# An attention kernel on eight cores: a third filling bank taken from the output of P times V, and part of the key sums and the normalising product moved to GpSimd

**Trace summary.** How to read it: one execution, slowest core, us unless ns; L and a number is a source line. 1 busy time by engine, 2 the same in 40 slices (tenths; PEclk the granted TensorE clock), 3 DMA queues, 4 the chain that set the end, 5 groups by cost and what they waited for, 6 DMA issues and landing times.

```text
span 2877.1 us, 40868 instructions; the slowest of 8 cores (2834.1 to 2877.1 us)
## 1 busy us (share of the span) xinstructions
PE 2416.4 (84%) x15080; PEld 1011.4 (35%) x15080; DVE 1851.2 (64%) x1709; ACT 1030.6 (36%) x1262; POOL 123.9 (4%) x108
## 2 busy tenths in 40 slices
PE   3898889986986899889899888868788767999996
PEld 1333334332332333334343333323333323444342
DVE  3215566877896889944568688869878834243343
ACT  3223344444453445433344444433333222222221
POOL 0000000000000000000000000010100111010111
PEclk8778999998998999999999999989998888999998
DMA  7445363254323322052521522162221144010111
GB/s 213 133 139 182 107 199 120 92 169 135 111 85 130 108 88 75 17 178 74 184 85 63 161 71 89 42 182 92 85 77 48 37 134 119 1 45 15 59 59 44
DMA packets 214753, 291.13 MB, mean 101 GB/s; under 512 B 108448, under 2 KB 154656, under 8 KB 211488
## 3 DMA queue, kind: packets, MB, share of 16 engines
q1 hardware_dynamic: 214560, 288.52, 32.0%
HBM read 196.21 MB, written 92.27 MB: 100 GB/s over the span
## 4 chain that ended last, share of the span: by engine, by line
PE 54%; DVE 18%; issue 13%; DMA 7%; ACT 6%; POOL 2%; SPq 1%; DVEq 0%; ACTq 0%; POOLq 0%
PE F L717 10%; PE F L718 9%; PE F L719 9%; PE O L855 8%; PE S L831 7%; DVE wsum L1150 5%; DVE r L1074 3%; DVE arB L1161 3%; ACT arB L1034 3%; PE S L717 2%; PE S L719 2%; PE S L718 2%; DMA stg<-qkv_wT 2%; DMA arA<-x_scr 2%; DVE arA L1061 1%
## 5 line engine op out<-in xcount | busy, mean ns | idle before, releaser
L1034 ACT ACTIVATE arB<-S,mneg 128x1024 f32<-128x1024 f32 (+6 forms) x640 | 585.7, 962 | 821.9 <-PE S L831 463.7
L717 PE MATMUL F<-arA 128*128 128x512 bf16 x1600 | 646.9, 404 | 276.3 <-DVE arA L1143 127.5
L718 PE MATMUL F<-arA 128*128 128x512 bf16 x1600 | 644.2, 403 | 0.0
L719 PE MATMUL F<-arA 128*128 128x512 bf16 x1600 | 642.4, 401 | 0.0
L1161 DVE TENSOR_TENSOR arB<-arB 128x2048 bf16<-128x2048 f32 x192 | 440.4, 2295 | 157.2 <-ACT arB L1034 157.1
L855 PE MATMUL O<-arB 128*64 128x512 bf16 (+7 forms) x3840 | 432.4, 360 | 30.9 <-DVE arB L1161 22.7
L831 PE MATMUL S<-arB 64*128 64x512 bf16 (+7 forms) x3840 | 417.8, 349 | 17.4 <-DMA arB<-vs_scr 9.1
L1150 DVE TENSOR_TENSOR wsum<-wsum,arB 128x2048 f32<-128x2048 f32 x168 | 383.5, 2282 | 0.0
L717 PEld LDWEIGHTS F<-arA 128*128 128x128 bf16 x1600 | 162.0, 101 | 553.9 <-issue 428.4
L855 PEld LDWEIGHTS O<-arB 128*64 128x64 bf16 x3840 | 188.3, 111 | 280.7 <-issue 184.1
L831 PEld LDWEIGHTS S<-arB 64*128 64x128 bf16 x3840 | 151.5, 96 | 261.0 <-issue 157.3
(11 more groups left out here) (79 smaller groups left out, 1549.8 us busy)
## 6 DMA issues: line engine op xcount, KB each, us to landing
arB<-ks_scr SPq DMA_DIRECT2D x80, 512.0 KB, 4.9
arB<-vs_scr SPq DMA_DIRECT2D x80, 512.0 KB, 6.3
xs_scr<-arA SPq DMA_DIRECT2D x12, 2048.0 KB, 13.3
arA<-xs_scr SPq DMA_DIRECT2D x12, 2048.0 KB, 9.4
stg<-x_fullT SPq DMA_DIRECT2D x32, 512.0 KB, 5.6
ks_scr<-arA SPq DMA_DIRECT2D x64, 256.0 KB, 2.5
vs_scr<-arA SPq DMA_DIRECT2D x64, 256.0 KB, 3.2
stg<-qkv_wT SPq DMA_DIRECT2D x24, 512.0 KB, 5.2
```

The lines of the kernel that those rows point to most:

```text
L717: e.matmul(out, lh, rh, start=start, stop=False)
L718: e.matmul(out, lh, rl, start=False, stop=False)
L719: return e.matmul(out, ll, rh, start=False, stop=stop)
L1034: e.activation(out=self.p32[G % 2][:, par, :, q0:512], in_=self.S[par][:, :, q0:512], func=AF.Exp, bias=self.mneg[:, u:u + 1], scale=0.125 ...
```

**Old kernel.**

| | us |
|---|---|
| runs of the kernel, median (lowest to highest) | 2858.19 (2857.81 to 2958.77) |
| profiled execution | 2878.61 |
| its span on the slowest core, core 4 | 2877.1 |
| spans of the eight cores in it | 2834.1 to 2877.1 |
| busy in the span: TensorE | 2416.4 (84%) |
| VectorE | 1851.2 (64%) |
| ScalarE | 1030.6 (36%) |
| GpSimd | 123.9 (4%) |

**Reference program.**

```python
qkv = jnp.einsum('btc,oc->bto', data, qkv_w) + qkv_b
att = jnp.einsum('bhqd,bhkd->bhqk', q, k) * scale
att = jnp.where(causal[None, None, :, :], att, -jnp.inf)
att = jax.nn.softmax(att, axis=-1)
out = jnp.einsum('bhqk,bhkd->bhqd', att, v)
x = _layernorm(x + (jnp.einsum('btc,oc->bto', out, out_w) + out_b))
H = gelu((x @ U1) @ V1 + b1)
x = _layernorm(x + (H @ U2) @ V2 + b2)
```

**Patch.** Three things are changed.

1. **Banks.** `O[1]` becomes a third filling bank; `open`, `fbank` and `pe_give` go by `NF = 3`. All units use `O[0]`. A new item "oc" stands behind a unit's last product: ScalarE copies `O[0]` to `t32`, and the next unit's first product waits for it (`a_oc` in place of `v_t32`).
2. **Key sums.** The sum is an item of its own, "s", which stands right behind "p" (the low half) in the list, so VectorE's order is kept, except that both low halves of a diagonal group now stand ahead of its two sums. Of the full groups those with an odd number, but for the unit's last full group, are summed by GpSimd into `tot` (`pool_s`): two adds of 128x1024, the first group of a unit one add. That is 1, 3 and 5 groups in a unit with g = 1, 2 and 3. VectorE sums the others into `wsum` and adds its two halves to `tot` at the end, two adds in place of one. `act_exp` waits for GpSimd's sum where the group before last was one of these.
3. **Normalising.** VectorE takes only the reciprocal, into `s32`; GpSimd multiplies `t32` by it in place (`g_div`), and n4 waits for that.

The core of the diff:

```diff
+NF = 3
...
-        while b >= 2 and b - 2 not in self.closed:
+        while b >= NF and b - NF not in self.closed:
...
+    def pooled(self, u, i):
+        return i % 2 == 1 and i < 4 * self.units[u][1] - 1
...
             self.put("p", G)
-            if i == 4 * g + 3:
-                self.put("n1", u)
+            self.summed = G
+            self.sum_up()
...
         if i == 4 * g + 3:
+            self.put("oc", u)
             self.after(1, "n2", u)
...
+        self.F = [...F{i}... for i in range(2)] + self.O[1:]
...
-        if i == 0 and u >= 2:
-            e.wait_ge(s["v_t32"], u - 1)
+        if i == 0 and u >= 1:
+            e.wait_ge(s["a_oc"], u)
...
+            elif kind == "oc":
+                e.wait_ge(s["t_pv"], w.first[k + 1])
+                if k > 0:
+                    e.wait_ge(s["v_n5"], k)
+                e.activation(out=self.t32, in_=self.O[0], func=AF.Copy, bias=0.0,
+                             scale=1.0).then_inc(s["a_oc"], 1)
             elif kind == "n4":
-                e.wait_ge(s["v_t32"], k + 1)
+                e.wait_ge(s["g_div"], k + 1)
...
-            if w.sums[G - 2]:
+            if w.pooled(*w.groups[G - 2]):
+                e.wait_ge(s["g_sum"], w.psums[G - 2])
+            elif w.sums[G - 2]:
                 e.wait_ge(s["v_sum"], w.sums[G - 2])
...
+            elif kind == "n3":
+                e.wait_ge(s["t_bank"], self.tno[k])
+                if k > 0:
+                    e.wait_ge(s["g_div"], k)
+                e.reciprocal(self.s32, self.fbank(k)).then_inc(s["v_bank"], 1)
...
+            if i == 4 * g - 1:
+                e.wait_ge(s["g_sum"], w.psums[G])
+                self.add(e, tot, tot, self.wsum[:, 0])
+                self.add(e, tot, tot, self.wsum[:, 1])
...
+    def pool_s(self, e, G):
+        w, s = self.w, self.s
+        u, i = w.groups[G]
+        tot, p = self.tot[u % 2], self.p32[G % 2]
+        e.wait_ge(s["a_exp"], 2 * G + 2)
+        if i == 1:
+            if u >= 2:
+                e.wait_ge(s["t_bank"], self.tno[u - 2])
+            e.tensor_tensor(tot, p[:, 0], p[:, 1], ALU.add).then_inc(s["g_sum"], 1)
+            return
+        for par in range(2):
+            e.wait_ge(s["g_sum"], w.psums[G] - 2 + par)
+            e.tensor_tensor(tot, tot, p[:, par], ALU.add).then_inc(s["g_sum"], 1)
...
+            elif kind == "n3":
+                e.wait_ge(s["v_bank"], self.gno[k])
+                e.wait_ge(s["a_oc"], k + 1)
+                e.tensor_tensor(self.t32, self.t32, self.s32, ALU.mult).then_inc(s["g_div"], 1)
```

More of the change, by code:

```diff
@@ L43, in __init__ @@
                 n += 1 if g == 0 and i == 0 else 2
+            elif self.pooled(u, i):
+                m += 1 if i == 1 else 2
             elif i > 0:
@@ L311, in merge, with sum_up @@
             self.step()
+    def sum_up(self):
+        if self.summed is None:
+            return
+        self.put("s", self.summed)
+        u, i = self.groups[self.summed]
+        if i == 4 * self.units[u][1] + 3:
+            self.put("n1", u)
+        self.summed = None
     def value(self, G):
@@ L485, in __init__ @@
         self.O = [self.nc.alloc_psum_tensor(f"O{i}", [128, 512], F32).ap() for i in range(2)]
[L486 removed]
+        self.F = [self.nc.alloc_psum_tensor(f"F{i}", [128, 512], F32).ap() for i in range(2)] + self.O[1:]
         self.opened = []
@@ L1176, in dve_p, with dve_s @@
                             self.ph[b][:, par, :, q0:512], ALU.subtract).then_inc(s["v_pl"], 1)
+    def dve_s(self, e, G):
+        w, s = self.w, self.s
+        u, i = w.groups[G]
+        g = w.units[u][1]
+        b = G % 2
+        tot = self.tot[u % 2]
+        if i < 4 * g:
+            if i > 0 and not w.pooled(u, i):
+                if i == 2:
+                    e.wait_ge(s["a_w"], self.aw_no[u])
+                ws = self.wsum.rearrange("p s h q -> p (s h q)")
+                self.add(e, ws, ws, self.p32f[b])
+            if i == 4 * g - 1:
+                e.wait_ge(s["g_sum"], w.psums[G])
+                self.add(e, tot, tot, self.wsum[:, 0])
+                self.add(e, tot, tot, self.wsum[:, 1])
+            return
+        for par in range(2):
+            q0 = 64 * (2 * i + par - 8 * g)
             if g == 0 and i == 0:
@@ L1264, in pool @@
                 e.tensor_tensor(self.xo, self.xo, self.rowb, ALU.add).then_inc(s["g_xo"], 1)
+            elif kind == "s" and w.pooled(*w.groups[k]):
+                self.pool_s(e, k)
+            elif kind == "n3":
+                e.wait_ge(s["v_bank"], self.gno[k])
+                e.wait_ge(s["a_oc"], k + 1)
+                e.tensor_tensor(self.t32, self.t32, self.s32, ALU.mult).then_inc(s["g_div"], 1)
             elif kind == "ln":
```

43 lines of the change are left out of this document (14 added, 29 removed).

**Effect.** The kernel now needs 4.1% less time.

The changed kernel takes 2744.15 us in the median of 10 runs, the kernel before 2863.51 us in 10 runs beside them. The ratio is 0.9591, 95% interval 0.9566 to 0.9616: faster by 117 us (110 to 124), where the forecast was 79 us on the profiled execution. In some executions the cores of one die or of both show a lower granted clock and take some per cent longer; ratios, and the times worked out from them, leave these out.

What follows compares the result with a forecast made beforehand. No engine is full; engines wait for each other, TensorE 241.7 us for banks. -166 + 72 + 7 + 8 = -79 us on 2878.6 gives 2799.6 us, 2780 us against the three runs' median; range 2690 to 2895 us.

Steps and rivals of the forecast that it cites:

- the bank's term: TensorE's waits for a bank: third bank removes two thirds of 241.7 us, 161, plus 5 in the prologue, -166 us.
- the product's term: Normalising product on GpSimd: hand-overs cost 8 us, 32 products leaving VectorE save 22 us.
- the sums' term: Key sums on GpSimd: adds take turns with VectorE's differences and sums, 1.8 us more per full pair, +72 us.
- output bank, copy: Single output bank of P times V with ScalarE's copy: costs nothing, 24 us in all without cover.
- joins +29: Joining the exact sum's halves on VectorE: two adds in place of one, 24 x 1.2 = 29 us more.
- TensorE's waits of this kind: Sign of being right: waits before filling tiles, sums and squares fall from 241.7 us to under 100 us.
- The 5 us for the first projection: Prologue, with 37.3 us of bank waits beside 19.9 us for split data: 5 us gained, as loads set the pace.
- The split by stage: Price of GpSimd's sums before joins: 58 us in stages 2, 3 and 6, 14 us in stage 7.
- the third rival: Long units: exponentials wait for GpSimd's second add, a pair takes 14.1 us; +70 us, 2928 us, chance 0.15.
- The first: Bank waits go almost wholly, 242 + 5 us, at the same cost: -160 us, 2699 us; chance 0.17.
- The second: Offload gives nothing: a pooled pair takes 12.6 us, 164 us eat the bank's 166 us; 2856 us, chance 0.20.
- The sign by stages: Stages 0, 1, 4 and 5 gain 40 us or more together, stage 3 about nothing.

Runs made afterwards that it cites:

- e10: Changed kernel with all key sums and the normalising product back on VectorE and two filling banks, single output bank with ScalarE's copy left: ratio 1.0005.
- e6: Changed kernel with all key sums and the normalising product back on VectorE, three filling banks and single output bank kept: ratio 0.9286.
- e1b: Second run of the changed kernel with all key sums back on VectorE, GpSimd's product and three filling banks kept: ratio 0.9276.
- e4_gpsimd_writes_only: Changed kernel with GpSimd filling the sum tile with a constant in place of each add: 2622.38 us in one run, 0.916 of the kernel before.
- The long fills: Changed kernel with each GpSimd add replaced by four fills of 128x1024: 2695.36 us in one run, 0.943 of the kernel before.

**Why the prediction came out as it did.**

The direction came out, and the pattern by stage in the main. The size missed by about 38 us: the bank's term was too small by 40 us, and the misses of the product's term and of the sums' term, 11 us each, cancel. By difference of ratios:

| term | predicted | measured |
|---|---|---|
| third bank | -166 | -206, -218 to -193 (e10 to e6) |
| output bank, copy | 0 | +1, -7 to +10 (before to e10) |
| product on GpSimd: hand-overs +8, off VectorE -22 | -14 | -3, -11 to +5 (e6 to e1b) |
| sums on GpSimd +72, joins +29 | +101 | +90, 79 to 101 (e1b to after) |
| sum | -79 | -117 |

**The third bank, mis-sized.** I took two thirds of the waits for a bank and counted only idle time. e10_output_bank_alone and e6_product_on_vector differ by the third bank alone. On core 1 the span is 200.9 us shorter with it: TensorE's idle time falls from 453.6 to 306.0 us, which is 147.5 us, and its busy time, with the same instructions, from 2395.0 to 2341.6 us, which is 53.4 us. Ahead of filling tiles, sums and squares alone the idle time falls from 337.7 to 136.3 us, but 63 us come back ahead of the products with V (27.1 to 90.5 us). So the idle time gives even less than my 166 us, and what the term lacked, put at nothing without a reason, is the busy time.

That is the clock. One place of the kernel before on core 1 shows it, first by stretch (columns as in the earlier trace rows), then in order of time:

```profile
2131.80:2138.40 6.60, 2.44 (x26) 0.96 (x22) 5.29 (x5) 3.14 (x5) 3.09 (x3) 1.00 0.01 5
2138.60:2145.30 6.70, 5.96 (x16) 2.02 (x18) 6.59 (x5) 0.00 (x0) 0.00 (x0) 0.50 0.67 157
2146.60:2153.00 6.40, 6.40 (x60) 3.15 (x57) 5.59 (x7) 2.46 (x4) 0.00 (x0) 1.00 0.00 1
```

```profile
2139.34 0.59 PE L717 MATMUL F<-arA 128*128 128x512 bf16 x1 [5.10 <-DVE arA L1117]
2139.72 0.63 PE L718 MATMUL F<-arA 128*128 128x512 bf16 x1
2140.14 0.63 PE L719 MATMUL F<-arA 128*128 128x512 bf16 x1
...
2147.65 0.38 PE L718 MATMUL F<-arA 128*128 128x512 bf16 x1
2147.87 0.38 PE L719 MATMUL F<-arA 128*128 128x512 bf16 x1
```

Within a wait of 5.10 us the granted clock falls to the lower of its two levels (0.50, which is 1.2 GHz). The tile's matmuls then start 0.43 us apart, and 0.22 us apart when the clock is back at 2.4 GHz. Of the 4800 matmuls of filling tiles 338 start at the lower level in e10_output_bank_alone and 130 in e6_product_on_vector, and the granted clock of core 1 is 0.930 and 0.958. The means of L717 in the earlier trace rows, 448 to 385 ns by stretch, go with the clock of the earlier trace rows, 0.81 to 0.97; I read them as idle rows only. That it is the shorter waits by which the third bank raises the clock is read from such places; no run here changed the clock by itself.

The mechanism held: TensorE's waits of this kind were to fall from 241.7 to under 100 us. On core 1 those that can be for a bank fall from 277 us (with the first projection's) to 80 us at most. The 5 us for the first projection was too little: 13.3 us on core 1.

**Sums on GpSimd.** The mechanism is the one predicted: adds and low halves take turns, low halves of tiles don't, a pair of full groups takes 11 us and not 9.5. The term with its join was 101 us, measured 90. The split by stage was off: the forecast, with joins, was 72 us for stages 2, 3 and 6 and 19 us for stage 7; on core 1 they cost 52.8 and 26.1 us. Stage 7 was thus hardly cheaper than stage 3 (28.3 us) for its free VectorE time. Stage 3 did not merely gain nothing, it lost 12.1 us: its bank gains 16.1 us there (e6_product_on_vector) and the sums take back 28.3.

One reason was incomplete. "The next exponentials of that buffer are due only a pair later" was my argument against the third rival. The exponentials do wait for GpSimd, 105 us on core 1. The long fills show that such lateness can cost by itself; its share of the 123 us between e4_gpsimd_writes_only and the changed kernel is not settled between nothing and about half. The adds hold up L1109 as well, the low half of the stored tile: its mean is 1450 ns where it was 748, 22 us in all, and 740 ns in e1b_sums_on_vector_again, which has GpSimd's product but not its sums. (The prediction speaks of 12 groups in a unit of the second size. It has 8; no sum uses the number.)

**The sums' gain, never large.** Compared with all sums on VectorE (0.9276), even sums on GpSimd that hold up nobody (e4_gpsimd_writes_only, 0.916) give only some 33 us for 72 sums of 2.28 us, 164 us of VectorE's time; the adds take back 123.

**Product and copy.** The copy cost nothing, as said: TensorE waited for it once, 5.9 us. The product, put at -14 us, gives 3 us (minus 5 to plus 11): the 22 us credited for VectorE were mostly paid back, as 19 us of longer sums. What the hand-overs cost by themselves was not measured.

**The rivals.** The first (waits go almost wholly, 247 us with the prologue) was too high by some 41 us, so no nearer than my 166, which was 40 us too low. The second (the sums eat it all) and the third did not come; without the third bank the rest of the change is slower by 78 us.

**The sign by stages.** Stages 0, 1, 4 and 5 were to give 40 us or more and gave 70.7.

**What to carry to other kernels.**

A change of several parts is worth undoing part by part even when it is faster: here one part gives 206 us, two give nothing, and one takes 90 back. A GpSimd that stands idle in a profile is no free adder beside a VectorE that works on two SBUF tiles: price each moved instruction at its full length in turn with VectorE's, and ask also who waits for the buffer that it gives free. When a change removes waits of TensorE, count its busy time as well as its idle time, and look at the granted clock, for here a quarter of the bank's gain came that way (53.4 of 200.9 us).

**What was not expected of the hardware.**

- GpSimd's fill of 128x1024, 0.96 us each and four in a row, left VectorE's differences at 2327 ns; adds of the same size made them 2957 ns. That a GpSimd instruction which only writes does not hold up VectorE is also what the same section of the Trainium skill (SBUF — State Buffer, Who interferes with whom) says; these two runs agree.
- GpSimd's product of 128x512 takes 1.26 us or 3.05 us: its least and median lengths over 32 are 1.26 and 3.05 us. 18 of them begin inside a low half of VectorE (L1186), and these are the ones that take about 3.05 us.
- With both inputs the same tile, GpSimd's product of 128x1024 took 1.89 us at the least, the add of two tiles 2.34 us.
- Busy time rose while work fell: VectorE in stage 3, 286.05 to 305.71 us with 20 sums fewer.
